# Two experts per tile: 256-row expert tiles made of two 128-row slots

## The chip, the cores and the metric

One core of a Trainium2 chip (trn2) runs the whole program. The metric is the device time of one execution in microseconds, median of several runs. Engines are named as in the profile: PE is TensorE's array, PEld its weight loads, DVE VectorE, ACT ScalarE, POOL GpSimd, SP SyncE. An engine's name with a "q" (PEldq, SPq) is its sequencer: it reads the instruction stream in order, does register arithmetic, waits on semaphores and hands matmuls or DMAs on. PEldq is the one sequencer of TensorE.

## The reference, cut to what matters

```
x = x + gnn(layernorm(x))          # 8 Euler steps, folded into powers of the adjacency matrix
y = layernorm(x)                   # 8192 tokens of 128 numbers
gates = top-2 of softmax(y @ router_w.T), normalised over the two
h = silu(y @ w1[e].T) * (y @ w3[e].T)        # 8 experts e, hidden width 341
out = x + sum over the token's 2 experts of gate * (h @ w2[e].T)
```

The reference computes all experts for all tokens. The kernel computes only the two chosen ones: 16,384 (token, expert) pairs.

## The kernel before, in words

All matmuls are done in float16 with each operand split into a high and a low part, so one product is three matmuls ("passes": hi*hi, hi*lo, lo*hi).

**First half.** Eight groups g of two batches (1024 tokens) run through the graph part, the second layer norm, the router logits and the top-2 choice. Each chosen (token, expert) pair gets a row in a DRAM buffer `slots` (`place`), in a region per expert; POOL scatters the rows with indirect DMAs (`scatter`, L507).

**Expert tiles.** `slots` is read in tiles of `SLOT` = 256 rows, each of one expert. The regions are rounded up to whole tiles, so `NTILES` = 71 tiles are always run (64 would hold the pairs alone). A table `tabi` in SBUF gives for each tile t its first row (`tabi[0:1, 0, t]`) and its expert (`tabi[0:1, 1, t]`). It is made in three parts by DVE (`table_counts`, `table_places`, `table_last_*`), brought to one partition by a small matmul (`table` on PE) and copied (`table_copy`): part 0 for tiles 0 to 39 after six groups, part 1 for 40 to 47, part 2 for 48 to 70 (`STARTS`). Parts 1 and 2 are made beside the first 16 tiles (`between`).

For each tile:

- SP (`load_tiles`) reads the tile's first row into a register (`value_load`, L418), waits until tile t-8 has left its input buffer, issues a DMA transpose of 256 rows into `XTf` (L421), then a plain DMA of the gates and destination rows into `XS` (L424). There are 8 buffers (`UNROLL`), so SP can be up to 8 tiles ahead. After its part 0 SP also writes padding rows behind each expert's region (L436, L437).
- PE `early` (L1603) loads the tile's expert number into a register. `front` (L1640 to L1642) makes the hidden layer before the activation: 3 chunks c by 2 weights (W1, W3) by 3 passes, 18 matmuls with 256 columns; the weight block is picked by the expert register (`bass.ds(e, 1)`). `back` (L1390 to L1392, inside `passes`) makes the output: 2 halves a of 128 rows by 3 chunks by 3 passes, 18 matmuls with 128 columns, with W2 picked by the register.
- ACT: Silu (L768; L761 in the first 16 tiles), the high part (L586), and the output scaled by the gate (L782, `y_out`). DVE: the product (L1342; L1327 in the first 16) and the low part (L1346; L1332). POOL puts the output rows into `ybuf` by indirect DMA (`put_tile`, L563).

The order on each engine is written by hand in `tiles_loop`. Tiles 0 to 15 ("narrow", `WIDE` = 16) use three PSUM banks and wait per chunk, since the last group's layer norm, router and tables are interleaved by `between(t)`. There PE does `early(t+2)`, `front(t+1)`, `back(t)`. From tile 16 on, tiles are "wide": two sets of banks, `front(t+2)`, `back(t)`, `early(t+3)`; steps 16 to 55 are a loop of 5 rounds of 8 tiles, the rest is unrolled. In the last 3 steps (`FIRST_SUM` = 68) and after them, ACT and DVE add the two expert outputs of each token to x (`sums`, `pair`, `combine`) from blocks that SP reads back (`load_y`, L455), and SP stores the result (L460).

The core of `front` and the addressing on which the prediction turns:

```
e = pe.snap(expert[u], min_val=0, max_val=E - 1)
for c in range(HC):
    for n, W in enumerate((W1, W3)):
        wp = lambda h: W[:, h, bass.ds(e, 1), c * P:(c + 1) * P].rearrange("p a h -> p (a h)")
        hi, lo = wp(0), wp(1)
        mm(o, hi, XTf[:, u, 0], start=True, stop=False)
        mm(o, hi, XTf[:, u, 1], start=False, stop=False)
        ins = mm(o, lo, XTf[:, u, 0], start=False, stop=True)
```

`wp(0)` and `wp(1)` each become one register instruction on PE's sequencer, ahead of the matmuls that use the address.

Of the kernel before, what the change touches and what calls it, by code (L numbers as in the profile page):

```python
# [35 lines left out]
P = 128  # L36
# [16 lines left out]
SLOT = 256  # L53
CAP = TOKENS + SLOT
NTILES = (2 * TOKENS + E * (SLOT - 1)) // SLOT
SPARES = NTILES - 2 * TOKENS // SLOT
# [8 lines left out]
FIRST_SUM = 68  # L65


def whole_tiles(groups):

    return (groups * 2 * TOKENS // NG - E * (SLOT - 1)) // SLOT // UNROLL * UNROLL  # L70

# [3 lines left out]
OLD = (2 * TOKENS // NG * (NG - 2) - STARTS[1] * SLOT + E * (SLOT - 1)) // SLOT + STARTS[2]  # L75
COLS = 2
NY = 8
# [75 lines left out]
def gnn_moe_kernel(nc, x, adj, adj_t, alpha, w_t, d, fc_w, fc_b, router_t, w1_t, w3_t, w2_t, c32, c16, pad, out):  # L153
    with ExitStack() as ctx:
# [112 lines left out]

        tab_width = NTILES + UNROLL + 1
        tabi = stage[:, 4 * HC * SLOT:4 * HC * SLOT + COLS * tab_width].bitcast(I32).rearrange("p (a t) -> p a t", a=COLS)
# [14 lines left out]
        XTf = carve(UNROLL * 2 * SLOT, F16, "p (r h s) -> p r h s", r=UNROLL, h=2)  # L284
        sil = stage[:, 0:2 * HC * SLOT].rearrange("p (r c s) -> p r c s", r=2, c=HC)
        hf = stage[:, 2 * HC * SLOT:4 * HC * SLOT].rearrange("p (r c s) -> p r c s", r=2, c=HC)
        Hh = carve(2 * 2 * HC * SLOT, F16, "p (r h c s) -> p r h c s", r=2, h=2, c=HC)
# [43 lines left out]
        def landed(t, u):  # L331

            return 16 * (t // UNROLL + 1) if isinstance(t, int) else 16 // UNROLL * (t - u) + 16
# [52 lines left out]
        def _(sp):  # L386
# [198 lines left out]
        def _(act):  # L585
# [149 lines left out]
            expert = [act.alloc_register(f"act_expert{u}") for u in range(UNROLL)]  # L735
# [20 lines left out]
            def silu(t, u):  # L756
                q = u % 2
                if narrow(t):
                    for c in range(HC):
                        act.wait_ge(s(f"h_done{c}"), t + 1)  # L760
                        nc.scalar.activation(sil[:, q, c], ps[:, c, 0:SLOT], ACT.Silu,  # L761
# [4 lines left out]
                else:  # L766
                    act.wait_ge(s(f"h_done{HC - 1}"), t + 1)
                    nc.scalar.activation(sil[:, q], banks(u)[:, :, 0:SLOT], ACT.Silu, scale=p2(-SW)).then_inc(s("sil"), 1)  # L768
# [5 lines left out]
            def y_out(t, u):  # L774
                e = act.snap(expert[u], min_val=0, max_val=E - 1)
# [5 lines left out]
                for a in range(2):  # L781
                    ins = nc.scalar.activation(Y[:, u % NY, a], ps[:, 4, a * D:(a + 1) * D], ACT.Identity,  # L782
                                               scale=XSf[:, u, a, bass.ds(e + 1, 1)])
# [17 lines left out]
        def _(dve):  # L801
# [393 lines left out]
            def table_counts(part, regions):  # L1195
# [7 lines left out]
                st.done(v.tensor_scalar(cum[:, part, 1:], cum[:, part, 1:], float(STARTS[part + 1] - STARTS[part]), None,  # L1203
# [67 lines left out]
            def table_copy(part):  # L1271

                a, b = STARTS[part], STARTS[part + 1]
                dve.wait_ge(s("tab_psum"), part + 1)
                v.tensor_copy(tabi[0:1, :, a:b],
                              psR[0:1, 3 * P:3 * P + COLS * (b - a)].rearrange("p (a t) -> p a t", a=COLS)).then_inc(s("table"), 1)
# [44 lines left out]
            def hidden(t, u):  # L1321
# [3 lines left out]
                def whole(c):  # L1325
                    dve.wait_ge(s(f"sil{c}"), t + 1)
                    v.scalar_tensor_tensor(hf[:, q, c], ps[:, c, SLOT:2 * SLOT], p2(-SW), sil[:, q, c],  # L1327
# [12 lines left out]
                else:  # L1340
                    dve.wait_ge(s("sil"), wide_count(t))
                    v.scalar_tensor_tensor(hf[:, q], banks(u)[:, :, SLOT:2 * SLOT], p2(-SW), sil[:, q],  # L1342
# [42 lines left out]
        def _(pe):  # L1385
# [160 lines left out]
            def table(part):  # L1546

                n = STARTS[part + 1] - STARTS[part]
# [151 lines left out]
```

## Time and profile before

| | before |
|---|---|
| median of 3 runs | 646.38 us (644.43 to 646.75) |
| the profiled execution's own time | 646.1 us |
| its span, first to last instruction | 644.3 us |
| granted TensorE clock, mean | 0.95 |
| PE busy | 556.6 us, 86% |
| DVE busy | 424.3 us, 66% |
| ACT busy | 353.0 us, 55% |
| POOL busy | 321.8 us, 50% |

Busy time of PE is the union of modelled matmul times, each longer than the time by which it delays the next one; the pitch from start to start is what a matmul costs. Sequencer instructions are not counted as busy: a stretch can read as 99% busy while the sequencer sets the pace. Tiles 0 to 15 lie in 341 to 415 us, tiles 16 to 70 in 415 to 609 us, the final sums after that.

### The profile page before, as it was taken

What the parts mean: (1) busy time and instruction counts of PE and PEld (TensorE: products, weight loads), DVE (VectorE), ACT (ScalarE), POOL (GpSimd) and SP (SyncE); (2) the same over time, 40 slices, a digit from 0 to 9 for tenths busy, and PEclk for the clock granted to TensorE, in tenths of its full rate; (3) what the DMA queues carried; (4) which work ended last, traced back from release to release, by engine and by line L of the source; (5) the groups of instructions that cost most, each with busy time, mean ns of one, the idle gap of its engine ahead of it and who ended that gap; (6) DMA issues with size and microseconds to landing.
All of it is one profiled execution on the core that took longest, in us unless ns stands there. A gap on an engine that the chain in (4) does not pass through costs nothing.

```text
span 644.3 us, 15714 instructions
## 1 busy us (share of the span) xinstructions
PE 556.6 (86%) x5061; PEld 411.9 (64%) x5062; DVE 424.3 (66%) x1390; ACT 353.0 (55%) x762; POOL 321.8 (50%) x360
## 2 busy tenths in 40 slices
PE   3989998997999999999979897789998799999700
PEld 1545574664767576666647786678887688888600
DVE  3976366676868677777648568846666366666664
ACT  2434247565463746465335687657676376777620
POOL 2100013273574757474742877647777466666600
PEclk9999999998999999999979989989999799999855
DMA  6452000310010111011114333423435443435688
GB/s 202 132 185 88 2 1 14 148 33 27 28 36 27 36 36 32 28 36 32 36 44 64 83 79 78 91 52 92 94 85 136 91 94 85 88 83 156 236 257 260
DMA packets 88117, 54.85 MB, mean 85 GB/s; under 512 B 63925, under 2 KB 80821, under 8 KB 86634
## 3 DMA queue, kind: packets, MB, share of 16 engines
q1 hardware_dynamic: 79418, 35.79, 22.4%
q0 software_dynamic: 8640, 18.30, 8.8%
q8 instruction: 34, 0.56, 0.4%
q14 instruction: 25, 0.20, 0.1%
HBM read 22.27 MB, written 24.58 MB: 73 GB/s over the span
## 4 chain that ended last, share of the span: by engine, by line
PE 59%; DVE 16%; POOL 8%; ACT 6%; issue 5%; DMA 3%; SPq 2%; DVEq 0%; ACTq 0%; POOLq 0%
PE ps L1390 13%; PE ps L1391 13%; PE ps L1392 13%; PE ps L1640 7%; PE ps L1642 6%; PE ps L1641 6%; POOL slots L507 4%; POOL rstd L528 2%; DVE stage L1327 1%; DMA B<-ybuf 1%; ACT xn L645 1%; DVE B L1332 1%; DVE gb L906 1%; DMA stage<-in_adj_t 1%; POOL rstd L496 1%
## 5 line engine op out<-in xcount | busy, mean ns | idle before, releaser
L563 POOL DMA_INDIRECT ybuf<-xu,B x142 | 141.7, 998 | 76.8 <-ACT xu L782 47.3
L507 POOL DMA_INDIRECT slots<-pay,idx x128 | 130.2, 1017 | 94.0 <-DVE idx L1088 59.9
L1640 PE MATMUL ps<-B,W 128*128 128x256 f16 x426 | 118.2, 278 | 22.4 <-DVE stage L1327 10.2
L1642 PE MATMUL ps<-B,W 128*128 128x256 f16 x426 | 118.0, 277 | 0.0
L1641 PE MATMUL ps<-B,W 128*128 128x256 f16 x426 | 117.8, 277 | 0.0
L1346 DVE TENSOR_TENSOR B<-stage,B 128x256 f16<-128x256 f32 x165 | 60.5, 422 | 51.4 <-ACT B L586 49.6
L1390 PE MATMUL ps<-W,B 128*128 x426 | 79.0, 224 | 2.0 <-ACT xu L782 2.0
L1391 PE MATMUL ps<-W,B 128*128 x426 | 78.7, 224 | 0.0
L1392 PE MATMUL ps<-W,B 128*128 x426 | 78.6, 223 | 0.0
L586 ACT ACTIVATE B<-stage 128x768 f16<-128x768 f32 (+2 forms) x104 | 65.4, 656 | 15.7 <-DVE stage L1327 10.7
L496 POOL TENSOR_TENSOR rstd<-var,mhalf 128x4 f32<-128x4 f32 x16 | 20.0, 1253 | 102.2 <-DVE var L821 102.0
L1342 DVE SCALAR_TENSOR_TENSOR stage<-ps,stage 128x768 f32<-128x768 f32 x55 | 52.7, 958 | 25.3 <-ACT stage L768 24.1
L768 ACT ACTIVATE stage<-ps 128x768 f32<-128x768 f32 x55 | 44.6, 811 | 40.7 <-PE ps L1642 39.6
L1640 PEld LDWEIGHTS ps<-B,W 128*128 x426 | 42.1, 99 | 37.0 <-issue 30.0
L586 ACT ACTIVATE zb<-ps 128x128 f16<-128x128 f32 (+1 forms) x128 | 28.3, 274 | 51.9 <-PE ps L1392 51.3
L782 ACT ACTIVATE xu<-ps,B 128x128 f32<-128x128 f32 x142 | 44.4, 363 | 21.5 <-PE ps L1392 20.5
L1390 PE MATMUL ps<-B,Xh 128*128 128x512 f16 x128 | 48.5, 379 | 2.9 <-DVE B L891 2.9
L971 DVE SCALAR_TENSOR_TENSOR X<-ps,X 128x128 f32<-128x128 f32 x64 | 18.5, 289 | 47.3 <-ACT zb L586 47.3
L1391 PE MATMUL ps<-B,Xh 128*128 128x512 f16 x128 | 48.5, 379 | 0.0
L1392 PE MATMUL ps<-B,Xh 128*128 128x512 f16 x128 | 48.5, 379 | 0.0
L1642 PEld LDWEIGHTS ps<-B,W 128*128 x426 | 42.2, 99 | 5.6
L1641 PEld LDWEIGHTS ps<-B,W 128*128 x426 | 42.3, 99 | 4.5
(245 smaller groups left out, 1403.7 us busy)
## 6 DMA issues: line engine op xcount, KB each, us to landing
X<-in_x SPq DMA_DIRECT2D x8, 512.0 KB, 4.1
out_rows<-X SPq DMA_DIRECT2D x8, 512.0 KB, 4.9
stage<-in_w_t SPq DMA_DIRECT2D x2, 1364.0 KB
ybuf<-xu,B POOLq DMA_INDIRECT x142
slots<-pay,idx POOLq DMA_INDIRECT x128, 2.4
gb<-ybuf SPq DMA_DIRECT2D x2, 1024.0 KB, 5.0
ub<-ybuf SPq DMA_DIRECT2D x2, 1024.0 KB, 7.5
zb<-ybuf SPq DMA_DIRECT2D x2, 1024.0 KB, 9.0
```

Of the source, the lines that this page charges most:

```text
L507: nc.gpsimd.indirect_dma_start(out=slots, out_offset=bass.IndirectOffsetOnAxis(ap=places[:, k, tt:tt + 1], axis=0), in_=rows[:, tt, :], in ...
L563: nc.gpsimd.indirect_dma_start(out=ybuf, out_offset=bass.IndirectOffsetOnAxis(ap=XS[:, u, a, 0:1], axis=0), in_=Y[:, u % NY, a, :], in_off ...
L586: copy = lambda o, i, sc=1.0: nc.scalar.activation(o, i, ACT.Copy, scale=sc)
L768: nc.scalar.activation(sil[:, q], banks(u)[:, :, 0:SLOT], ACT.Silu, scale=p2(-SW)).then_inc(s("sil"), 1)
L1342: v.scalar_tensor_tensor(hf[:, q], banks(u)[:, :, SLOT:2 * SLOT], p2(-SW), sil[:, q], ALU.mult, ALU.mult).then_inc(s("h_whole"), 1)
L1346: ins = v.tensor_tensor(Hh[:, q, 1, c], hf[:, q, c], Hh[:, q, 0, c], ALU.subtract)
L1390: mm(out_ap, lhs(0), rhs(0), start=first, stop=False)
L1391: mm(out_ap, lhs(0), rhs(1), start=False, stop=False)
L1392: return mm(out_ap, lhs(1), rhs(0), start=False, stop=last)
L1640: mm(o, hi, XTf[:, u, 0], start=True, stop=False)
L1641: mm(o, hi, XTf[:, u, 1], start=False, stop=False)
L1642: ins = mm(o, lo, XTf[:, u, 0], start=False, stop=True)
```

## The change

A tile keeps its 256 rows (`TILE`), but is now two slots of `SLOT` = 128 rows, each with its own expert and its own first row. Regions are rounded up to 128 rows, so 136 slots, 68 tiles, are always run, three fewer. `tabi` has an entry per slot. The parts become tiles 0 to 43, 44 to 51 and 52 to 67. `FIRST_SUM` is 65, `OLD` 60 instead of 63; the loop still covers steps 16 to 55. The activations on ACT and DVE keep their shapes. The rows of padding and of the dummy region shrink with `SLOT`.

```diff
-SLOT = 256
+SLOT = 128
+TILE = 2 * SLOT
...
-NTILES = (2 * TOKENS + E * (SLOT - 1)) // SLOT
+NTILES = -(-((2 * TOKENS + E * (SLOT - 1)) // SLOT) // 2)
...
-FIRST_SUM = 68
+FIRST_SUM = 65
...
+        def slot_expert(t, a):
+
+            pair = tabi[0:1, 1, 2 * t:2 * t + 2] if isinstance(t, int) else \
+                tabi[0:1, 1].rearrange("p (t a) -> p t a", a=2)[:, bass.ds(t, 1)].rearrange("p t a -> p (t a)")
+            return pair[:, a:a + 1]
...
-            return 16 * (t // UNROLL + 1) if isinstance(t, int) else 16 // UNROLL * (t - u) + 16
+            return 32 * (t // UNROLL + 1) if isinstance(t, int) else 32 // UNROLL * (t - u) + 32
...
-                    r = sp.value_load(tabi[0:1, 0, t:t + 1], min_val=0, max_val=ROWS - SLOT)
+                    row = [sp.value_load(tabi[0:1, 0, n:n + 1], min_val=0, max_val=ROWS - SLOT) for n in (2 * t, 2 * t + 1)]
                     if t >= UNROLL:
                         sp.wait_ge(s("h_done2"), t - UNROLL + 1)
-                    sp.dma_start_transpose(XTf[:, u], slots.bitcast(F16)[bass.ds(r, SLOT), 0:2 * D]).then_inc(s(f"xt{u}"), 16)
+                    for a in range(2):
+                        sp.dma_start_transpose(XTf[:, u, :, a * SLOT:(a + 1) * SLOT],
+                                               slots.bitcast(F16)[bass.ds(row[a], SLOT), 0:2 * D]).then_inc(s(f"xt{u}"), 16)
                     if t >= UNROLL:
                         sp.wait_ge(s(f"put{u % NY}"), 32 * ((t - UNROLL) // NY + 1))
-                    sp.dma_start(XS[:, u], slots[bass.ds(r, SLOT), D:].rearrange("(a p) w -> p a w", a=2)).then_inc(s(f"xs{u}"), 16)
+                    for a in range(2):
+                        sp.dma_start(XS[:, u, a], slots[bass.ds(row[a], SLOT), D:]).then_inc(s(f"xs{u}"), 16)
...
             def expert_of(t, u):
-                act.reg_load(expert[u], tabi[0:1, 1, t:t + 1] if isinstance(t, int) else tabi[0:1, 1, bass.ds(t, 1)])
+                for a in range(2):
+                    act.reg_load(expert[u][a], slot_expert(t, a))
...
             def early(t, u):
 
-                pe.reg_load(expert[u], tabi[0:1, 1, t:t + 1] if isinstance(t, int) else tabi[0:1, 1, bass.ds(t, 1)])
+                for a in range(2):
+                    pe.reg_load(expert[u][a], slot_expert(t, a))
...
                     for n, W in enumerate((W1, W3)):
-                        wp = lambda h: W[:, h, bass.ds(e, 1), c * P:(c + 1) * P].rearrange("p a h -> p (a h)")
-                        o = (ps[:, c] if narrow(t) else banks(u)[:, c])[:, n * SLOT:(n + 1) * SLOT]
-                        hi, lo = wp(0), wp(1)
-                        mm(o, hi, XTf[:, u, 0], start=True, stop=False)
-                        mm(o, hi, XTf[:, u, 1], start=False, stop=False)
-                        ins = mm(o, lo, XTf[:, u, 0], start=False, stop=True)
+                        for a in range(2):
+                            wp = lambda h: W[:, h, bass.ds(e[a], 1), c * P:(c + 1) * P].rearrange("p a h -> p (a h)")
+                            o = (ps[:, c] if narrow(t) else banks(u)[:, c])[:, n * TILE + a * SLOT:n * TILE + (a + 1) * SLOT]
+                            rows = lambda h: XTf[:, u, h, a * SLOT:(a + 1) * SLOT]
+                            hi, lo = wp(0), wp(1)
+                            mm(o, hi, rows(0), start=True, stop=False)
+                            mm(o, hi, rows(1), start=False, stop=False)
+                            ins = mm(o, lo, rows(0), start=False, stop=True)
...
                 for a in range(2):
                     o = ps[:, 4, a * D:(a + 1) * D]
                     for c in range(HC):
-                        wp = lambda h: W2[:, h, bass.ds(e, 1), c, :].rearrange("p a d -> p (a d)")
+                        wp = lambda h: W2[:, h, bass.ds(e[a], 1), c, :].rearrange("p a d -> p (a d)")
```

How the instructions stand on PE and SP, before and now. A row is one instruction with its line, its output and inputs, and the shape of its output (partitions x columns); ISA and REGISTER_ALU are register instructions of the sequencer (address arithmetic), TENSOR_LOAD reads a number from SBUF into a register. Lines 1640, 1641, 1642 of before are 1657, 1658, 1659 now; 1390, 1391, 1392 are 1404, 1405, 1406; 1603 is 1618; 421 and 424 are 432 and 437.

PE, in a tile of the loop, from the load of the expert number to the first W1 and W3 products of chunk 0 in `front`, before:

```order
L1603 ISA
L1603 TENSOR_LOAD stage
L1626 ISA
L1632 REGISTER_ALU
L1640 ISA
L1640 MATMUL ps<-B,W 128x256
L1641 MATMUL ps<-B,W 128x256
L1642 ISA
L1642 MATMUL ps<-B,W 128x256
L1640 REGISTER_ALU
L1640 MATMUL ps<-B,W 128x256
L1641 MATMUL ps<-B,W 128x256
```

and now (the second pair of ISA belongs to the second slot; the W3 products follow in the same way with REGISTER_ALU):

```order
L1618 ISA
L1618 TENSOR_LOAD stage
L1618 ISA
L1618 TENSOR_LOAD stage
L1641 ISA
L1647 REGISTER_ALU
L1657 ISA
L1657 MATMUL ps<-B,W 128x128
L1658 MATMUL ps<-B,W 128x128
L1659 ISA
L1659 MATMUL ps<-B,W 128x128
L1657 ISA
```

Each matmul of 256 columns has become two of 128, and each register instruction two: a `front` has 24 instead of 12 of these, a tile two loads instead of one.

PE, in `back` of a tile of the loop, from the last chunk of the first half on, before: the second half uses the addresses of the first again and has no register instruction.

```order
L1390 ISA
L1390 MATMUL ps<-W,B 128x128
L1391 ISA
L1391 MATMUL ps<-W,B 128x128
L1392 MATMUL ps<-W,B 128x128
L1390 MATMUL ps<-W,B 128x128
L1391 MATMUL ps<-W,B 128x128
L1392 MATMUL ps<-W,B 128x128
```

and now:

```order
L1404 ISA
L1404 MATMUL ps<-W,B 128x128
L1405 ISA
L1405 MATMUL ps<-W,B 128x128
L1406 MATMUL ps<-W,B 128x128
L1404 ISA
L1404 MATMUL ps<-W,B 128x128
L1405 ISA
L1405 MATMUL ps<-W,B 128x128
L1406 MATMUL ps<-W,B 128x128
```

A `back` has 12 register instructions instead of 6.

SP, one tile of `load_tiles`, before:

```order
L418 TENSOR_LOAD stage
L418 ISA x2
L421 ISA
L421 DMA_TRANSPOSE B<-slots 128x2x256
L424 ISA
L424 DMA B<-slots 128x2x9
```

and now:

```order
L428 TENSOR_LOAD stage
L428 ISA x2
L428 TENSOR_LOAD stage
L428 ISA x2
L432 ISA
L432 DMA_TRANSPOSE B<-slots 128x2x128
L432 ISA
L432 DMA_TRANSPOSE B<-slots 128x2x128
L437 ISA
L437 DMA B<-slots 128x9
L437 ISA
L437 DMA B<-slots 128x9
```

Each load, transpose and plain DMA of a tile stands twice, the transposes with half the columns.

## Rows read from the trace of the kernel before

**Rows 1.** The page, the chain that ended last: shares of the span by engine.

```profile
PE 59%; DVE 16%; POOL 8%; ACT 6%; issue 5%; DMA 3%; SPq 2%; DVEq 0%; ACTq 0%; POOLq 0%
```

**Rows 2.** Timeline of PE, first matmul of tiles 42, 49, 50 [idle <-releaser].

```profile
511.35 0.28 PE L1640 MATMUL ps<-B,W 128*128 128x256 f16 x1
...
533.47 0.28 PE L1640 MATMUL ps<-B,W 128*128 128x256 f16 x1
...
537.00 0.28 PE L1640 MATMUL ps<-B,W 128*128 128x256 f16 x1 [0.39 <-issue]
```

**Rows 3.** Timeline of PE, a `back` ends and a `front` begins: start, us, engine, line.

```profile
523.70 0.22 PE L1391 MATMUL ps<-W,B 128*128 x1
523.75 0.22 PE L1392 MATMUL ps<-W,B 128*128 x1
523.98 0.28 PE L1640 MATMUL ps<-B,W 128*128 128x256 f16 x1
524.09 0.27 PE L1641 MATMUL ps<-B,W 128*128 128x256 f16 x1
```

**Rows 4.** Instructions by line, 520.72 to 523.86 us: count, ns min/median/max, first and last start.

```profile
L1640 PEldq FUSED_REGOPS  x3: 46/46/46, 520.7 to 521.7; - x3
L1642 PEldq ALU_OP  x3: 32/32/32, 521.1 to 522.1; - x3
L1648 PEldq FUSED_REGOPS  x1: 41/41/41, 522.2 to 522.2; - x1
L1390 PEldq FUSED_REGOPS  x3: 46/46/46, 522.4 to 522.9; - x3
L1391 PEldq FUSED_REGOPS  x3: 46/46/46, 522.5 to 523.0; - x3
L1603 PEldq FUSED_REGOPS  x1: 46/46/46, 523.2 to 523.2; - x1
L1603 PEldq TENSOR_LOAD <-stage x1: 355/355/355, 523.3 to 523.3; - x1
L1626 PEldq MOVE  x1: 29/29/29, 523.7 to 523.7; - x1
```

**Rows 5.** Timeline of PE, first matmul of tiles 0, 1, 5, 16, 17 [idle <-releaser].

```profile
341.40 0.27 PE L1640 MATMUL ps<-B,W 128*128 128x256 f16 x1
...
349.83 0.27 PE L1640 MATMUL ps<-B,W 128*128 128x256 f16 x1
...
370.76 0.28 PE L1640 MATMUL ps<-B,W 128*128 128x256 f16 x1 [3.30 <-DVE stage L1327]
...
415.16 0.28 PE L1640 MATMUL ps<-B,W 128*128 128x256 f16 x1 [1.64 <-DVE stage L1327]
...
421.49 0.28 PE L1640 MATMUL ps<-B,W 128*128 128x256 f16 x1 [3.00 <-DVE stage L1275]
```

**Rows 6.** Chain in order of time: the transpose of tile 40, until its landing.

```profile
499.00 3.32 DMA B<-slots
```

**Rows 7.** Timeline of PE, end: tile 70's `front`, first and last matmul of its `back`.

```profile
600.60 0.28 PE L1640 MATMUL ps<-B,W 128*128 128x256 f16 x1
...
607.27 0.29 PE L1390 MATMUL ps<-W,B 128*128 x1 [1.01 <-ACT xu L782]
...
609.08 0.31 PE L1392 MATMUL ps<-W,B 128*128 x1
```

**Rows 8.** Timeline of SP: the last padding write, then two tiles issued without a wait.

```profile
497.72 0.52 SPq L437 DMA_DIRECT2D slots<-in_pad  x1
499.00 1.25 SPq L421 DMA_TRANSPOSE B<-slots  x1
500.45 0.42 SPq L424 DMA_DIRECT2D B<-slots  x1
501.59 1.21 SPq L421 DMA_TRANSPOSE B<-slots  x1
```

**Rows 9.** Chain in order of time, a matmul of 256 columns at the lower clock.

```profile
423.12 0.21 PE ps L1640
```

More of the change, by code:

```diff
@@ L733, in _ @@
                 body(g)
-            expert = [act.alloc_register(f"act_expert{u}") for u in range(UNROLL)]
+            expert = [[act.alloc_register(f"act_expert{u}_{a}") for a in range(2)] for u in range(UNROLL)]
             def expert_of(t, u):
-                act.reg_load(expert[u], tabi[0:1, 1, t:t + 1] if isinstance(t, int) else tabi[0:1, 1, bass.ds(t, 1)])
+                for a in range(2):
+                    act.reg_load(expert[u][a], slot_expert(t, a))
             act.wait_ge(s("table"), 1)
@@ L760, in silu @@
                         act.wait_ge(s(f"h_done{c}"), t + 1)
-                        nc.scalar.activation(sil[:, q, c], ps[:, c, 0:SLOT], ACT.Silu,
+                        nc.scalar.activation(sil[:, q, c], ps[:, c, 0:TILE], ACT.Silu,
                                              scale=p2(-SW)).then_inc(s(f"sil{c}"), 1)
@@ L767, in silu @@
                     act.wait_ge(s(f"h_done{HC - 1}"), t + 1)
-                    nc.scalar.activation(sil[:, q], banks(u)[:, :, 0:SLOT], ACT.Silu, scale=p2(-SW)).then_inc(s("sil"), 1)
+                    nc.scalar.activation(sil[:, q], banks(u)[:, :, 0:TILE], ACT.Silu, scale=p2(-SW)).then_inc(s("sil"), 1)
             def hidden_hi(t, u):
@@ L774, in y_out @@
             def y_out(t, u):
-                e = act.snap(expert[u], min_val=0, max_val=E - 1)
+                e = [act.snap(expert[u][a], min_val=0, max_val=E - 1) for a in range(2)]
                 act.wait_ge(s("y_done"), t + 1)
@@ L1202, in table_counts @@
                 st.wait()
-                st.done(v.tensor_scalar(cum[:, part, 1:], cum[:, part, 1:], float(STARTS[part + 1] - STARTS[part]), None,
+                st.done(v.tensor_scalar(cum[:, part, 1:], cum[:, part, 1:], float(2 * (STARTS[part + 1] - STARTS[part])), None,
                                         ALU.min))
@@ L1271, in table_copy @@
             def table_copy(part):
-                a, b = STARTS[part], STARTS[part + 1]
+                a, b = 2 * STARTS[part], 2 * STARTS[part + 1]
                 dve.wait_ge(s("tab_psum"), part + 1)
                 v.tensor_copy(tabi[0:1, :, a:b],
-                              psR[0:1, 3 * P:3 * P + COLS * (b - a)].rearrange("p (a t) -> p a t", a=COLS)).then_inc(s("table"), 1)
+                              psR[0:1, TAB:TAB + COLS * (b - a)].rearrange("p (a t) -> p a t", a=COLS)).then_inc(s("table"), 1)
             def table_first():
@@ L1546, in table @@
             def table(part):
-                n = STARTS[part + 1] - STARTS[part]
+                n = 2 * (STARTS[part + 1] - STARTS[part])
                 pe.wait_ge(s("tab_rows"), part + 1)
@@ L1597, in _ @@
                 body(g)
-            expert = [pe.alloc_register(f"expert{u}") for u in range(UNROLL)]
+            expert = [[pe.alloc_register(f"expert{u}_{a}") for a in range(2)] for u in range(UNROLL)]
             def early(t, u):
-                pe.reg_load(expert[u], tabi[0:1, 1, t:t + 1] if isinstance(t, int) else tabi[0:1, 1, bass.ds(t, 1)])
+                for a in range(2):
+                    pe.reg_load(expert[u][a], slot_expert(t, a))
             def between(t):
@@ L1624, in front @@
             def front(t, u):
-                e = pe.snap(expert[u], min_val=0, max_val=E - 1)
+                e = [pe.snap(expert[u][a], min_val=0, max_val=E - 1) for a in range(2)]
                 pe.wait_ge(s(f"xt{u}"), landed(t, u))
@@ L1647, in back @@
                 q = u % 2
-                e = pe.snap(expert[u], min_val=0, max_val=E - 1)
+                e = [pe.snap(expert[u][a], min_val=0, max_val=E - 1) for a in range(2)]
                 pe.wait_ge(s("h_parts"), t + 1)
```

29 lines of the change are left out of this document (16 added, 13 removed).

## Prediction

> **What bounds the kernel now.** I read the chain that ended last: PE holds 59% of it [rows 1]. Of the stretch that the change touches, 341 to 609 us, the wide tiles are the larger part [rows 5, 7], so I asked for their pace: from the first matmul of tile 42 to that of tile 49 are 22.12 us, 3.16 us a tile, with no wait among them; every eighth tile takes 3.53, since the loop's branch comes in [rows 2]. That looks like a full array, but it is not quite. A matmul of 256 columns delays the next by 0.11 us, one of 128 by 0.055 [rows 3]; 18 of the first and 18 of the second need 2.96 us. After the last matmul of a `back` the next `front` starts 0.23 us later instead of 0.055 [rows 3].
>
> The missing part is seen one level up, in the sequencer [rows 4]. In one tile it starts the 12 register instructions of `front` at 520.7 and is through with them at 522.2: 0.12 us apiece, although each is booked with 32 or 46 ns. Two instructions (L1648 and a semaphore wait) take 0.2 us. The six of `back` go from 522.4 to 523.0, again 0.12 us apiece, whether one matmul stands between two of them or two. The eleven matmuls behind the last of them cost the sequencer hardly anything: at 523.2 it is at the next register instruction, and the load of the next expert number begins at 523.3. It ends after 0.36 us, the move follows at 523.7, and the next `front` starts at 523.9 in the sequencer, 523.98 in the array [rows 3]. The sum, 1.5 + 0.2 + 0.8 + 0.7 = 3.2 us, is the pace of 3.16 up to rounding. So a wide tile is bound by PE's sequencer, and the array follows it by a narrow margin (2.96 against 3.16). That is the reading on which the forecast rests.
>
> In tiles 0 to 15 the array also has the last group's matmuls, and the waits on DVE at L1327 [rows 5] say that DVE's chain (tables, product, low part) decides there. From tile 1 to tile 16 are 65.33 us, 4.36 us a tile.
>
> **The change part by part.** The sum is made against the profiled execution: 644.3 us of span, 646.1 us in all, 0.3 below the median of 646.38.
>
> *Three tiles fewer.* At 3.16 us each this is 9.5 us, if nothing else changed. Padding writes and the dummy region get smaller too; no one waits for the latter.
>
> *The split of `front`'s matmuls.* 36 of 128 columns instead of 18 of 256: the pitch is proportional to the columns, so the array needs the same 2.96 to 3.0 us a tile. Nothing.
>
> *Register instructions on PE.* `front` has 24 instead of 12, `back` 12 instead of 6, in the same rhythm of one and two matmuls between them. 18 more at 0.12 us are 2.16 us a tile. They are on the path: the sequencer is already the slower of the two. The bounds: at least 18 times their booked 32 to 46 ns, 0.7 us; at most 18 times 0.125, 2.25 us. I take 0.12 because it is the spacing measured in both `front` and `back`, in the same code.
>
> *The second load of an expert number.* One more register instruction and one more load with what follows, 0.1 + 0.4 = 0.5 us in the wide tiles [rows 4]. Bounds: 0.5, and nothing at all if the two loads overlapped, for which no row speaks; I take 0.5.
>
> So a wide tile takes 3.16 + 2.16 + 0.5 = 5.82 us of sequencer time, and the array, with 3.0 us of work, waits for it. ACT, DVE and POOL keep their work per tile, and each got through it in 3.16 us; they now have slack.
>
> *Wide tiles.* Before, from tile 16's first matmul to tile 70's: 600.60 - 415.16 = 185.4 us [rows 5, 7]. Now 16 to 17: 6.33 us before [rows 5], the chain through `front`, ACT, DVE and the last table; its `front` grows from 18 x 0.11 to 24 x 0.12, by 0.9, so 7.2. Then 50 tiles (17 to 67) at 5.82, 291.0, and five branches at 0.37, 1.8. Together 300.0 us, 114.6 more. Before's wait at tile 40, whose transpose is issued at 499.00, behind the padding writes on SP, and lands 3.32 us later [rows 6, 8], is gone in this sum: 8 tiles of buffer are 47 us now.
>
> *Narrow tiles.* The sequencer needs 24 and 12 register instructions (4.3 us), two loads at 0.36 with their gaps, and four small ones (0.4): 5.5 us. That is more than the 4.36 of DVE's chain, so DVE waits instead. 15 tiles at 5.5 are 82.5; one of them has more already (the wait of 3.30 us before tile 5 [rows 5] and 3.3 of work), 1.1 us; and about 1.0 where the last group's matmuls don't overlap. 84.6 against 65.3: 19.3 more. Tile 0's `front` adds 0.9.
>
> *SP.* Before, 2.59 us from one transpose to the next without a wait: load and its arithmetic 0.7, transpose 1.21 to 1.25, a gap of 0.2, plain DMA 0.42 [rows 8]. Now two loads (1.25), two transposes, two plain DMAs (0.8) and gaps (0.4). What half a transpose costs to issue no row shows. Bounds: half, 0.61, and the same, 1.21. With the plain DMA's 0.4 as the fixed part and the rest halved it is 0.81, which I take. That gives 4.05 us a tile (3.65 to 4.85): more than 3.16, so before's pace could not be held, but less than 5.82. PE is the cover; if PE were fast, SP would be late next (a rival below). The transposes' bytes are the same.
>
> *Tables, ACT's registers.* The table matmuls and DVE's steps have twice the entries in the same number of instructions, and DVE has slack in that stretch. ACT's second load and registers, under 1 us a tile, hide in a period of 5.82. Nothing.
>
> *End.* From tile 70's first matmul to the last matmul of its `back` were 8.5 us [rows 7]; the longer `front` adds 0.9. The sums behind it are the same chain.
>
> Sum: 0.9 + 19.3 + 114.6 + 0.9 = 135.7 us. 646.1 + 135.7 = **782 us**.
>
> A rule that would make it worse: the Trainium skill ("TensorE: Matmul & The Clock Gate", section "Wait — 56ns, not 53.3ns?") says that with hardware decoding off the sequencer spends about 62 ns on each matmul, which bounds the pace once the array's work on one is shorter. By it the 18 added matmuls would cost 1.1 us a tile more, and the sum would be 858. The eleven matmuls that pass between 523.0 and 523.2 [rows 4] say that matmuls are cheap here.
>
> **Rivals.**
>
> 1. *Register instructions hide.* If what I read as sequencer time were back-pressure of a full queue, the split would be free, and only the three tiles would count: 646.1 - 9.5 = 637 us. For it: the booked 46 ns, and the array is 94% occupied. Against: the spacing is 0.12 also where the array has just run dry. It decides if all that is added costs less than 9.5 / 68 = 0.14 us a tile. 3%.
> 2. *SP sets the pace instead.* Given rival 1's cheap registers, SP at 4.05 us a tile falls behind. At 415 us, with tile 16 begun, at most tile 23 is issued; the other 44 at 4.05, 10.2 us of padding writes (8 at 1.28, [rows 8]) and 3.3 to land [rows 6] let tile 67 start at 606.7. PE at its old pace would reach it at 591.1 (600.6 less 9.5), so SP is 15.6 late: 637 + 16 = 652 us. At 4.85 it is 51 late, 687 us; at 3.65 it hardly lags. For it: SP's pace before had only 0.6 us a tile in hand. Against: PE's own pace of 5.82. 4%.
> 3. *The clock falls.* PE's array works about half of the time now. At the lower level a matmul of 256 columns takes 0.21 us [rows 9], so 54 of 128 take 5.8 us: just the sequencer's time. With queue overlap I put 0.2 us a wide tile and 3 us for the last group on top: 782 + 10 + 5 + 3 = 800 us, with 5 for narrow tiles. Without overlap a tile is `front` 3.8 + `back` 1.9 + 1.4 = 7.1 us, and the time near 860, which needs the lower level throughout. For it: an array that is busy half of the time. Against: nothing between two tiles leaves it idle for much over 1 us. 12%.
> 4. *Matmuls cost the sequencer too.* Eleven of them pass in at most 0.2 us [rows 4], 0.02 each. 18 more a tile would be 0.36 us, 24 us over 68 tiles: 806 us. For it: a matmul has to be read by someone. Against: the spacing doesn't grow where two stand between instead of one. 2%. (By the page's figure above it would be 858.)
>
> **How the numbers follow.** Forecast 79%, rivals 3, 4, 12 and 2%. What two executions can tell apart is about 0.5%. The range reaches down to 748: the second load free (0.5 x 68 = 34 us less) with all else as summed. It reaches up to 820: the clock's case with some loss, or 0.13 instead of 0.12 for each instruction (12 us) and longer loads. Slower: the forecast, rivals 3 and 4 and nearly all of rival 2, 96%; 1% for no change, at rival 2's near end, where SP's lag just eats the three tiles; faster 3%, rival 1.
>
> **What the profile after would show.** First matmul to first matmul of wide tiles 5.8 us apart; FUSED_REGOPS and ALU_OP on PE's sequencer still 0.12 us apart; matmuls of 128 columns in twos and threes with idle of "issue" between them; PE busy under 70% in the wide stretch; SP waiting for PE, each transpose issued in 0.6 to 1.2 us; POOL waiting more for ACT. Wrong if tiles come every 3.2 us (rival 1), if PE waits for "DMA B<-slots" tile after tile (rival 2), or if the granted clock is at the lower level for long stretches (rival 3).

## The result, and the profile after

The changed kernel takes 786.95 us (median of 4 runs, 785.97 to 787.8), the kernel before on the same chip 646.03. The ratio is 1.2185, 95% interval 1.2165 to 1.2206: slower by 22%. The prediction said 782. The profiled execution took 787.8 us, its span is 786.0, so the span grew by 141.7 us against the 135.7 that the sum gave.

The page of the changed kernel, busy time by engine and then the chain that ended last:

```profile
PE 655.0 (83%) x6177; PEld 473.9 (60%) x6178; DVE 420.2 (53%) x1378; ACT 343.7 (44%) x750; POOL 319.8 (41%) x354
...
PE 60%; DVE 14%; issue 10%; ACT 8%; POOL 5%; DMA 2%; SPq 0%; ACTq 0%; DVEq 0%; POOLq 0%
```

PE's share of the chain hardly moved, 60% for 59% [rows 1]; what grew is "issue", 10% for 5%, time in which the array waits for nothing that the profile shows. PE's busy time rose by 98 us although its columns of work fell with the three tiles. Both mean the same: the array was handed its matmuls late, and each modelled matmul time of 0.22 us bridges the gap to the next one. The place to read is once more the pace from tile to tile.

Timeline of PE in the changed kernel, first matmul of tiles 46 to 50 (start us, us, engine, line, operands; in brackets the idle time before and its releaser), as [rows 2] of before:

```profile
617.09 0.23 PE L1657 MATMUL ps<-B,W 128*128 128x128 f16 x1 [0.98 <-DVE stage L1356]
...
622.93 0.23 PE L1657 MATMUL ps<-B,W 128*128 128x128 f16 x1 [0.98 <-DVE stage L1356]
...
628.77 0.23 PE L1657 MATMUL ps<-B,W 128*128 128x128 f16 x1 [1.00 <-DVE stage L1356]
...
634.62 0.23 PE L1657 MATMUL ps<-B,W 128*128 128x128 f16 x1 [0.99 <-DVE stage L1356]
...
640.89 0.23 PE L1657 MATMUL ps<-B,W 128*128 128x128 f16 x1 [1.44 <-issue]
```

A wide tile takes 5.84 us (17.53 / 3), one with the loop's branch 6.27. The forecast was 5.82. The releaser "DVE stage" is no cause: at every eighth tile, with the branch before it, the same wait is longer and called "issue", and with the same work on DVE a tile passes in 2.97 us when PE has fewer register instructions (the same for the kernel before, below). PE's sequencer shows what it is. Its instructions by line in the changed kernel, one tile from 563.9 to 569.8 us (count, ns min/median/max, first and last start), as [rows 4] of before:

```profile
L1657 PEldq FUSED_REGOPS  x6: 46/46/46, 564.0 to 566.2; - x6
L1657 PEldq ALU_OP  x6: 32/32/32, 564.5 to 566.7; - x6
...
L1659 PEldq FUSED_REGOPS  x6: 46/46/46, 564.1 to 566.4; - x6
L1659 PEldq ALU_OP  x6: 32/32/32, 564.6 to 566.8; - x6
...
L1665 PEldq FUSED_REGOPS  x1: 38/38/38, 566.9 to 566.9; - x1
...
L1404 PEldq FUSED_REGOPS  x6: 46/46/46, 567.1 to 568.4; - x6
L1405 PEldq FUSED_REGOPS  x6: 46/46/46, 567.3 to 568.6; - x6
...
L1618 PEldq FUSED_REGOPS  x2: 46/58/69, 568.7 to 569.2; - x2
L1618 PEldq TENSOR_LOAD <-stage x2: 297/300/302, 568.8 to 569.3; - x2
```

24 register instructions of `front` from 564.0 to 566.8, 12 of `back` from 567.1 to 568.6, on average 0.12 to 0.13 us from one to the next (0.112 and 0.124 mostly, at most 0.17) although each is booked with 32 or 46 ns, then the two loads. There is no gap in which this sequencer waits: its time is the tile's time.

SP in the changed kernel, two tiles (timeline, "SPq" rows; x2 is two DMAs issued one after the other), and its transposes and plain DMAs over the whole run by line, as [rows 8] of before:

```profile
611.73 2.50 SPq L432 DMA_TRANSPOSE B<-slots  x2
614.43 0.96 SPq L437 DMA_DIRECT2D B<-slots  x2
616.67 2.50 SPq L432 DMA_TRANSPOSE B<-slots  x2
619.38 0.96 SPq L437 DMA_DIRECT2D B<-slots  x2
```

```profile
L432 SPq DMA_TRANSPOSE B<-slots x136: 1167/1190/2336, 337.6 to 714.5; - x136
...
L437 SPq DMA_DIRECT2D B<-slots x136: 332/342/1422, 340.4 to 716.5; - x136
```

A transpose of 128 rows takes 1.19 us to issue, one of 256 rows took 1.21 to 1.25 [rows 8]. The price is by the piece, and I had put 0.81. SP's round of a tile is 4.94 us (616.67 - 611.73), not 4.05. It lies under PE's 5.84, so it cost nothing here, but by 0.9 us and not by the 1.8 that I saw.

### The profile page after: what moved, and what is told of

Read it like the earlier page. It is cut to its first block, busy times and chain, and to the rows that moved or that the text cites. A ratio compares the mean times of both kernels' runs of the same rounds, so it can differ in the third digit from the quotient of the medians.

```text
span 786.0 us, 19792 instructions
## 1 busy us (share of the span) xinstructions
PE 655.0 (83%) x6177; PEld 473.9 (60%) x6178; DVE 420.2 (53%) x1378; ACT 343.7 (44%) x750; POOL 319.8 (41%) x354
## 4 chain that ended last, share of the span: by engine, by line
PE 60%; DVE 14%; issue 10%; ACT 8%; POOL 5%; DMA 2%; SPq 0%; ACTq 0%; DVEq 0%; POOLq 0%
PE ps L1657 13%; PE ps L1405 11%; PE ps L1404 11%; PE ps L1406 10%; PE ps L1659 8%; PE ps L1658 6%; DVE stage L1356 5%; ACT stage L782 5%; POOL slots L520 3%; POOL rstd L541 1%; DMA B<-ybuf 1%; DVE gb L920 1%; ACT xn L658 1%; DMA stage<-in_adj_t 1%; POOL rstd L509 1%
## 5 line engine op out<-in xcount | busy, mean ns | idle before, releaser
L1657 PE MATMUL ps<-B,W 128*128 128x128 f16 x816 | 184.7, 229 | 61.5 <-DVE stage L1356 35.5
L1659 PE MATMUL ps<-B,W 128*128 128x128 f16 x816 | 184.7, 229 | 0.0
L1658 PE MATMUL ps<-B,W 128*128 128x128 f16 x816 | 182.2, 226 | 0.0
L1657 PEld LDWEIGHTS ps<-B,W 128*128 x816 | 81.0, 99 | 89.9 <-issue 72.6
L1356 DVE SCALAR_TENSOR_TENSOR stage<-ps,stage 128x768 f32<-128x768 f32 x52 | 49.8, 958 | 125.2 <-ACT stage L782 125.2
L782 ACT ACTIVATE stage<-ps 128x768 f32<-128x768 f32 x52 | 42.2, 811 | 139.6 <-PE ps L1659 139.6
L1404 PE MATMUL ps<-W,B 128*128 x408 | 93.4, 231 | 9.1 <-ACT xu L796 2.0
L1360 DVE TENSOR_TENSOR B<-stage,B 128x256 f16<-128x256 f32 x156 | 57.0, 421 | 76.8 <-ACT B L599 72.3
L1405 PE MATMUL ps<-W,B 128*128 x408 | 93.3, 231 | 0.2
L1406 PE MATMUL ps<-W,B 128*128 x408 | 90.2, 224 | 0.0
L1659 PEld LDWEIGHTS ps<-B,W 128*128 x816 | 81.3, 100 | 8.2 <-issue 0.3
L1658 PEld LDWEIGHTS ps<-B,W 128*128 x816 | 82.4, 101 | 0.0
L796 ACT ACTIVATE xu<-ps,B 128x128 f32<-128x128 f32 x136 | 42.6, 364 | 66.0 <-PE ps L1406 65.9
L599 ACT ACTIVATE B<-stage 128x768 f16<-128x768 f32 (+2 forms) x101 | 62.3, 647 | 3.9 <-DVE stage L1341 3.3
L1404 PEld LDWEIGHTS ps<-W,B 128*128 128x128 f16 x408 | 40.1, 98 | 23.2 <-issue 18.2
```

The costliest lines, as they stand in the source:

```text
L599: copy = lambda o, i, sc=1.0: nc.scalar.activation(o, i, ACT.Copy, scale=sc)
L782: nc.scalar.activation(sil[:, q], banks(u)[:, :, 0:TILE], ACT.Silu, scale=p2(-SW)).then_inc(s("sil"), 1)
L1356: v.scalar_tensor_tensor(hf[:, q], banks(u)[:, :, TILE:2 * TILE], p2(-SW), sil[:, q], ALU.mult, ALU.mult).then_inc(s("h_whole"), 1)
L1360: ins = v.tensor_tensor(Hh[:, q, 1, c], hf[:, q, c], Hh[:, q, 0, c], ALU.subtract)
L1404: mm(out_ap, lhs(0), rhs(0), start=first, stop=False)
L1405: mm(out_ap, lhs(0), rhs(1), start=False, stop=False)
```

## The experiments

All ratios are to the kernel before, run beside each experiment on the same chip. Its medians were 645.58 us for the first four experiments, 646.29 for the next four and 645.94 for the last two.

### The split of the matmuls alone

The kernel before; its 18 `front` matmuls of 256 columns are 36 of 128, with the register instructions as they were.

```diff
...
-                        mm(o, hi, XTf[:, u, 0], start=True, stop=False)
...
+                        for a in range(2):
+                            o = (ps[:, c] if narrow(t) else banks(u)[:, c])[:, n * SLOT + a * P:n * SLOT + (a + 1) * P]
+                            rows = lambda h: XTf[:, u, h, a * P:(a + 1) * P]
+                            hi, lo = wp(0), wp(1)
+                            mm(o, hi, rows(0), start=True, stop=False)
...
```

> The kernel before with one edit: each matmul of 256 columns in front is made as two of 128 columns, one behind the other, with the same weight address, so the sequencer has its 12 register instructions as before and the array the same columns. Sequencer theory (an address costs 0.12 us, a matmul next to nothing): no change, 643 to 650 us, tiles still 3.16 us apart. Rival 'small matmuls are dear' (0.02 us of sequencer for each of the 18 more): 670 us. With 62 ns for each, as the Trainium skill has it for decoding in microcode (page 'TensorE: Matmul & The Clock Gate', section 'Wait — 56ns, not 53.3ns?'): 725 us.

Measured: 647.37 us, 1.0021 (1.0005 to 1.0037). 1,278 more matmuls cost 1.4 us by the ratio and 1.8 by the medians, 0.02 to 0.03 us a tile. Timeline of PE in it, the fourth and the last matmul of one tile's 54:

```profile
545.66 0.22 PE L1642 MATMUL ps<-B,W 128*128 128x128 f16 x1
...
548.45 0.22 PE L1392 MATMUL ps<-W,B 128*128 x1
```

These are 50 steps of 0.056 us without a pause, and two of them are 0.112 for the 0.109 of one matmul of 256 columns: the array takes nearly as long as before. In the same stretch the sequencer also works off its register instructions, so handing a matmul on costs it next to nothing.

### The registers alone

The kernel before with 71 tiles and its SP, and PE with the changed kernel's two registers and its split matmuls: 24 and 12 register instructions and two loads a tile. Both registers hold the same expert. The edit, in part:

```diff
-            expert = [pe.alloc_register(f"expert{u}") for u in range(UNROLL)]
+            expert = [[pe.alloc_register(f"expert{u}_{a}") for a in range(2)] for u in range(UNROLL)]
...
-                e = pe.snap(expert[u], min_val=0, max_val=E - 1)
+                e = [pe.snap(expert[u][a], min_val=0, max_val=E - 1) for a in range(2)]
...
```

> PE's part of the change alone: 71 tiles of one expert as before, SP as before, but PE loads the expert number twice into two registers and takes the addresses of each half from its own, so 24 + 12 register instructions and two loads a tile. Sequencer theory: each wide tile 5.84 us as in the changed kernel, the time that of the changed kernel plus three tiles: 787 + 17.5 = 804 us (798 to 810). If SP's two transposes were what slows the changed kernel, this one would stay near 646 us.

Measured: 798.41 us, 1.2352 (1.2311 to 1.2393). PE's part alone brings all of the loss, with the columns, the tables, the tile count and SP as before; the split within it costs nothing to speak of (the run above). Timeline of PE in it, first matmul of tiles 46 and 47:

```profile
613.08 0.23 PE L1643 MATMUL ps<-B,W 128*128 128x128 f16 x1 [0.88 <-DVE stage L1342]
...
618.78 0.23 PE L1643 MATMUL ps<-B,W 128*128 128x128 f16 x1 [0.88 <-DVE stage L1342]
```

5.70 us a tile, 0.14 less than in the changed kernel. There the two loads need an address instruction each (L1618 above, x2); here both use one.

### SP's part alone

The kernel before with SP's two loads, two half transposes and two plain DMAs a tile, PE as it was.

```diff
...
-                    sp.dma_start_transpose(XTf[:, u], slots.bitcast(F16)[bass.ds(r, SLOT), 0:2 * D]).then_inc(s(f"xt{u}"), 16)
+                    for a in range(2):
+                        sp.dma_start_transpose(XTf[:, u, :, a * P:(a + 1) * P],
+                                               slots.bitcast(F16)[bass.ds(row[a] + a * P, P), 0:2 * D]).then_inc(s(f"xt{u}"), 16)
...
```

> SP's part of the change alone: 71 tiles of one expert as before, PE as before, but SP reads the row twice, and issues two transposes of 128 rows and two plain DMAs a tile. The transposes of the changed kernel were issued in 1.19 us each, as long as those of twice the size, so SP needs 4.8 us a tile. Theory: PE now waits for SP; from tile 23 at 415 us on, 47 tiles x 4.8 + 10 + 3 us end 53 us later than before: about 700 us (685 to 710). If SP's issues overlapped or were hidden by the 8 buffers: 646 us. If they cost only half each as I had assumed: 665 us.

Measured: 757.76 us, 1.1717 (1.1675 to 1.1758), 58 us above what I expected. SP's part costs 112 us by itself, PE's 153. Waits of PE in this run, by line and releaser (us in total, times, longest):

```profile
PE ps L1643 <- DMA B<-slots: 98.2, 48, 12.9
```

Timeline of SP in it, three tiles, the third with a slow issue:

```profile
644.38 2.50 SPq L422 DMA_TRANSPOSE B<-slots  x2
647.08 0.95 SPq L427 DMA_DIRECT2D B<-slots  x2
649.30 2.51 SPq L422 DMA_TRANSPOSE B<-slots  x2
652.00 0.95 SPq L427 DMA_DIRECT2D B<-slots  x2
654.24 2.51 SPq L422 DMA_TRANSPOSE B<-slots  x2
656.94 1.75 SPq L427 DMA_DIRECT2D B<-slots  x2
```

4.93 us a tile (654.24 - 644.38 over 2), and now and then an issue that takes 0.4 to 1.3 us longer, 13 of 284. From its first transpose at 335.5 us to its last pair at 709.3 SP had no wait for a buffer: 70 rounds of 4.95 are 346, the slow issues 12, the padding writes 11, the rest small. The price of a half transpose was right in my 685 to 710; what was wrong above all is the start. I let SP have 8 tiles of lead when tile 16 begins; at 4.95 a round against PE's 4.36 in the narrow tiles it has none. At 415 us it issues tile 15 and not tile 23, which is 40 of the 58 us, and tile 16 is already 9 us late (424.40 for 415.16). The rest is the round of 4.95 for 4.8 and the slow issues.

### The changed kernel with one expert register

The changed kernel, in which PE uses the first slot's expert for both, so that it has 18 register instructions and one load a tile. This leaves the second slot's own expert out.

```diff
-                e = [pe.snap(expert[u][a], min_val=0, max_val=E - 1) for a in range(2)]
+                e = [pe.snap(expert[u][0], min_val=0, max_val=E - 1)] * 2
```

> The changed kernel, but PE takes the expert of the first slot for both (left out: the second slot's own expert, where it differs; PE's second load and half of its register instructions). SP, ACT and the 68 tiles as changed. Sequencer theory: PE is back at 3.16 us a tile, and SP at 4.8 us a tile is the next limit, rival 2 of the prediction at its upper end: 687 to 700 us. If registers were not the cause: 787 us. If SP did not limit: 637 us.

Measured: 743.79 us, 1.1521 (1.1478 to 1.1563); 44 us above what I expected, and for the same reason: PE waits 95.2 us for "DMA B<-slots" in 46 places. Taking PE's cost away uncovers SP's.

### The changed kernel with fewer address instructions

The next run asks whether this floor is SP's for any PE. Nothing is left out here: the address of a block is worked out once, ahead of the matmuls, in a form that fits one register instruction. The constants are the byte addresses of W1 and W3 in it.

```diff
+                    for W in (W1, W3):
+                        for a in range(2):
+                            for h in range(2):
+                                ap = W[:, h, bass.ds(e[a], 1), c * P:(c + 1) * P].rearrange("p a h -> p (a h)")
+                                pe.lower_val(ap.offset * 2 + (97054 if W is W1 else 109342))
...
+                for a in range(2):
+                    for c in range(HC):
+                        for h in range(2):
+                            pe.lower_ap(W2[:, h, bass.ds(e[a], 1), c, :].rearrange("p a d -> p (a d)"))
```

> The changed kernel (68 tiles, two experts in a tile, its SP unchanged), but the address of a weight or activation tile is worked out in one step ahead, so that TensorE's sequencer has 15 register instructions for a tile in place of 36 (9 before the front matmuls, 6 before the back ones). Registers as the only limit: 5.84 - 21 x 0.118 = 3.36 us a tile, 787 - 67 x 2.4 = 630 us or so. SP as the second limit, right behind (in the run with SP's part alone its round took 5.32 us on average, 4.95 without its slow issues): no better than the run in which both slots took one expert, 744 us; range 738 to 752. If it falls between, at 700 or so, SP's round isn't what held the two runs of the first batch.

Measured: 745.27 us, 1.1517 (1.144 to 1.1594), 1.5 us from the run above with a PE that works with both experts. Its PE waits 97.5 us for "DMA B<-slots", 45 times. So the floor is SP's. (The 5.32 us that this expectation gives for SP's round also holds the padding writes; without them and the slow issues it is 4.95.)

### The same for the kernel before

```diff
+                    for W in (W1, W3):
+                        for h in range(2):
+                            ap = W[:, h, bass.ds(e, 1), c * P:(c + 1) * P].rearrange("p a h -> p (a h)")
+                            pe.lower_val(ap.offset * 2 + (97054 if W is W1 else 109342))
...
+                for c in range(HC):
+                    for h in range(2):
+                        pe.lower_ap(W2[:, h, bass.ds(e, 1), c, :].rearrange("p a d -> p (a d)"))
```

> The kernel before with the same one-step addresses: 9 register instructions a tile in place of 18. Sequencer theory: 3.16 us a tile becomes what the 54 matmuls need by themselves (36 x 0.055 + 9 small rows of 0.11, some 2.96 us), and the branch every eighth tile shows less: 646 - 54 wide tiles x 0.2 to 0.24 = 632 to 636 us. If the sequencer doesn't bind the kernel before (array or VectorE's stage does), 646 +- 2.

Measured: 639.52 us, 0.9886 (0.9819 to 0.9952). The pace is what was expected; the gain is 3.5 us short of the least expected. Timeline of PE in it, first matmul of tiles 40, 46 and 47:

```profile
501.89 0.39 PE L1644 MATMUL ps<-B,W 128*128 128x256 f16 x1 [9.53 <-DMA B<-slots]
...
522.46 0.27 PE L1644 MATMUL ps<-B,W 128*128 128x256 f16 x1
...
525.43 0.27 PE L1644 MATMUL ps<-B,W 128*128 128x256 f16 x1
```

A wide tile takes 2.97 us, the array's own 18 x 0.11 + 18 x 0.055, and the next `front` follows without a pause. (A tile has 36 matmuls here; the expectation counts 54, those of the changed kernel, and comes to the same time.) The sequencer, which went from one instruction to the next without a pause before, now stands still twice in a tile (steps of 0.53 us from 522.90 and 0.62 from 523.83). That settles the main reading of the prediction: the kernel before was bound by its sequencer, by 0.19 us a tile. But tile 40 still comes at 501.89 (502.55 before), since its transpose stands on SP behind the padding writes. All but 0.7 us of what PE wins ahead of it, it waits there. The rest of the gain comes behind it: tile 70 starts at 594.25 for 600.60 [rows 7], 6.4 us earlier, and that is the run's gain.

### A second load alone

The kernel before with a second load of the expert number a tile, used by `back`.

```diff
...
-                pe.reg_load(expert[u], tabi[0:1, 1, t:t + 1] if isinstance(t, int) else tabi[0:1, 1, bass.ds(t, 1)])
+                for a in range(2):
+                    pe.reg_load(expert[u][a], tabi[0:1, 1, t:t + 1] if isinstance(t, int) else tabi[0:1, 1, bass.ds(t, 1)])
...
```

> The kernel before, TensorE's sequencer with a second load of a register a tile (the back matmuls take the second one), nothing else. A load costs TensorE's queue 0.3 us and what stands with it 0.12 to 0.15: 0.46 us x 71 = +33 us, 675 to 680. If a load overlaps the matmuls queued ahead of it: 646 to 650.

Measured: 657.35 us, 1.0152 (1.0082 to 1.0223): +11 and not +33. Timeline of PE in it, first matmul of tiles 46 and 47, and the loads by line in one tile:

```profile
528.51 0.28 PE L1641 MATMUL ps<-B,W 128*128 128x256 f16 x1 [0.33 <-issue]
...
532.03 0.28 PE L1641 MATMUL ps<-B,W 128*128 128x256 f16 x1 [0.37 <-issue]
```

```profile
L1604 PEldq TENSOR_LOAD <-stage x2: 299/303/307, 513.2 to 513.5; - x2
L1604 PEldq FUSED_REGOPS  x1: 46/46/46, 513.1 to 513.1; - x1
```

The wide tile takes 3.50 us, 0.34 more: the second load starts 0.36 us behind the first and shares its address instruction. 54 wide tiles make 18 us of it, the narrow tiles hide it, and 8.6 us come back at tile 40, which is no longer late: a PE that is slower than SP does not see the padding writes. The loads don't overlap. My 33 us had 0.46 for the 0.34 of a load without its own address instruction, charged it to the narrow tiles too, and left the pause out.

### The registers with fewer instructions

The run with the registers alone again, 36 register instructions turned into 15.

```diff
-                e = pe.snap(expert[u], min_val=0, max_val=E - 1)
+                e = [pe.snap(expert[u][a], min_val=0, max_val=E - 1) for a in range(2)]
...
+                                pe.lower_val(ap.offset * 2 + (97054 if W is W1 else 109342))
```

> TensorE's part of the change alone (71 tiles, two registers, two loads, SP as before: 798 us with 36 register instructions) with 15 of them in place of 36. If each costs 0.12 us: 798 - 71 x 21 x 0.118 = 622, but the matmuls bind before that at 2.96 us a tile, and two loads stand by themselves: 640 to 665, likeliest 652. If the count of registers isn't the cost and the second register's dependence is: above 700.

Measured: 662.36 us, 1.0236 (1.0167 to 1.0304). From 798 to 662 by 21 fewer register instructions a tile: the wide tile goes from 5.70 to about 3.56 us. Its instructions by line in one tile, 512.9 to 516.4 us:

```profile
L1641 PEldq FUSED_REGOPS  x6: 60/74/74, 512.9 to 513.6; - x6
...
L1663 PEldq FUSED_REGOPS  x6: 74/74/74, 514.1 to 514.7; - x6
```

The fuller form of the instruction is booked with 74 ns in place of 46 and takes 0.13 us in place of 0.12: the six of L1663 start within 0.66 us, five steps of 0.132. So two or three steps of arithmetic in one instruction cost nearly what one step costs. 36 at 0.12 less 15 at 0.13 are 2.4 us a tile, of which 2.1 show; between groups of these instructions the sequencer's steps are 0.18 to 0.24 us long, and why was not tried. The second register by itself is not what costs: that would have left the time above 700. Two registers with two loads and 71 tiles then stand 2.4% behind before.

### The padding writes spread out

The kernel before, and the one with one-step addresses, with SP's eight padding writes one at a time after every third tile from tile 16 on. They need the final counts, and DVE's copy of these starts at 408.2 us, 80 us before SP came to them.

```diff
-            load_tiles(0, STARTS[1])
+            load_tiles(0, WIDE + 1)
             sp.wait_ge(s("pad_st"), 16)
             sp.wait_ge(s("regions"), 1)
             for e in range(E):
                 row = sp.value_load(padrow[0:1, e:e + 1], min_val=0, max_val=DUMMY - SLOT)
                 sp.dma_start(slots[bass.ds(row, SLOT), :], pad[e * SLOT:(e + 1) * SLOT, :]).then_inc(s("pad_st"), 16)
+                load_tiles(WIDE + 1 + 3 * e, min(WIDE + 4 + 3 * e, STARTS[1]))
```

> The kernel before, whose SP writes its eight padding blocks one at a time after every third tile from tile 16 to 37, while it has 8 tiles of lead and waits for buffers, instead of all at once ahead of tile 40 (9.65 us in one piece; first matmuls of tiles 40 and 41 come 6.1 and 2.5 us late against 3.16). If that block is what makes the pause: -8 us, 637 to 640. If SP then has too little room (2.59 + 1.2/3 = 3.0 us a tile against TensorE's 3.16) and the pause only moves: 644 to 648.

Measured: 637.28 us, 0.9873 (0.9852 to 0.9893). Timeline of PE in it, first matmul of tiles 40 and 41, 3.13 us apart:

```profile
495.87 0.28 PE L1640 MATMUL ps<-B,W 128*128 128x256 f16 x1
...
499.00 0.28 PE L1640 MATMUL ps<-B,W 128*128 128x256 f16 x1
```

> The same with the one-step addresses of TensorE (639.5 us without the spread writes, its pause there 9.7 + 2.5 us). If both parts add up: 628 to 632. SP's 3.0 us a tile stands against TensorE's 2.97 here, so that some of the pause may come back as waits for the transposes: up to 636.

Measured: 630.56 us, 0.976 (0.9738 to 0.9782). Both parts add up to 15.4 us, the fastest version of this study, 20% under the changed kernel. One tile before tile 40, tile 38, still came 1.4 us late.

## Why the prediction was right, point by point

The terms were 6.0 us too small in all (141.7 for 135.7): 1.6 in the narrow tiles, 2.4 in the wide ones, 1.5 at the end, and 0.6 in what tile 0 does. No large error hides another.

- **What bounds the kernel: right.** Fewer register instructions alone gave 2.97 us a tile, more of them alone gave 5.70. A wide tile grew by 2.68 us. 2.54 of it are there with the registers alone; less 0.34 for the second load that leaves 2.20 for 18 instructions, 0.122 apiece, their spacing and not their booked time.
- **The split: nothing, right.** 1.4 to 1.8 us measured.
- **The second load: 0.5 us, about right.** 0.34 for the load and 0.14 for its address instruction: 0.48. The pause at tile 40, which a slower PE gives back, was in the sum; it was left out in what I expected of the run with the second load.
- **Wide tiles: 300.0, measured 302.4** (437.51 to 739.88). Timeline of PE in the changed kernel, first matmul of tiles 0, 1, 16, 17 and 67, as [rows 5, 7]:

```profile
342.96 0.23 PE L1657 MATMUL ps<-B,W 128*128 128x128 f16 x1
...
351.28 0.22 PE L1657 MATMUL ps<-B,W 128*128 128x128 f16 x1
...
437.51 0.23 PE L1657 MATMUL ps<-B,W 128*128 128x128 f16 x1 [0.94 <-issue]
...
445.49 0.29 PE L1657 MATMUL ps<-B,W 128*128 128x128 f16 x1 [2.79 <-DVE stage L1289]
...
739.88 0.23 PE L1657 MATMUL ps<-B,W 128*128 128x128 f16 x1 [0.77 <-issue]
```

 Tile 16 to 17 is 7.98 for the 7.2 of the sum; the rest is the loop's first round, in which the tiles from 19 to 25 take 5.96 to 6.40 us each. Busy times by window of the changed kernel (window, length, then PE, PEld, DVE, ACT and POOL busy with their counts, the granted clock, DMA share, GB/s): the whole wide stretch, three of these slow tiles, and a later stretch at the lower clock, inside tile 34.

```profile
445.00:740.00 295.00, 240.64 (x2702) 194.92 (x2702) 101.88 (x199) 108.04 (x200) 116.02 (x113) 0.96 0.27 65
456.70:474.70 18.00, 14.48 (x162) 11.31 (x162) 6.16 (x12) 6.58 (x13) 8.48 (x9) 1.00 0.28 62
546.50:549.90 3.40, 3.35 (x32) 3.35 (x33) 1.09 (x3) 0.11 (x1) 2.72 (x3) 0.50 0.30 77
```

 So the clock is not what slows them: tiles 19 to 21 are slow at the full clock, and tile 34 takes 5.86 us with the clock halved for 3.4 of them. What slows the first round stays open.
- **Narrow tiles: 84.6, measured 86.2** (351.28 to 437.51). Most take 5.7 to 6.0 us instead of 5.5, as in the run with the registers alone (86.1), so it is PE's part that was sized a little low.
- **Tile 0: mis-sized.** From tile 0 to tile 1 it is 8.32 us, 8.43 before, not 0.9 more. Tile 0 itself starts 1.6 us later (342.96 for 341.40), but it starts anywhere from 340.7 to 344.1 in these runs, also where SP or the addresses alone were changed. What moves it stays open.
- **The end: +0.9, measured +2.4.** The stretch from the last tile's first matmul to the end went from 43.7 to 46.1 us. 2.1 of it lie between that matmul and the last of the last `back` (10.6 us for 8.5). Timeline of PE, first matmuls of the last three `back`s in the changed kernel, then of the first two of them in the kernel before (the third is in [rows 7]):

```profile
743.15 0.23 PE L1404 MATMUL ps<-W,B 128*128 x1
...
745.84 0.23 PE L1404 MATMUL ps<-W,B 128*128 x1 [1.01 <-ACT xu L796]
...
748.69 0.29 PE L1404 MATMUL ps<-W,B 128*128 x1 [1.01 <-ACT xu L796]
```

```profile
602.58 0.22 PE L1390 MATMUL ps<-W,B 128*128 x1
...
604.82 0.23 PE L1390 MATMUL ps<-W,B 128*128 x1 [1.01 <-ACT xu L782]
```

 `front` grew by 1.3 us and not by 0.9 (3.27 for 1.98), and the sum forgot that two more `back`s with 12 register instructions stand behind it, 0.4 us longer each (2.69 and 2.85 for 2.24 and 2.45). The last `back` takes 1.8 us in both kernels: its matmuls start 0.107 us apart, twice the 0.055 of [rows 3], at the lower level of the clock, 1.2 GHz. There the array sets the pace, and the register instructions hide.
- **SP: the mis-sized term.** "What half a transpose costs to issue no row shows [...] it is 0.81, which I take": 1.19 measured, next to the upper bound of 1.21. Its round of 4.05 is 4.94, and beyond the transposes 0.13 lies in loads and gaps. The forecast didn't suffer, since PE's 5.84 covers either. Rival 2 did: with SP as the only limit the time is 745 us (changed tiles) to 758 (71 tiles), not 652 to 687. So PE's part and SP's part each cost over 110 us alone, and the smaller one hides under the larger.
- **Rival 1 (registers hide): fell** by the run with the registers alone.
- **Rival 3 (the clock): did not come.** The mean granted clock is 0.95 as before. The array works half of the time, but no part of a wide tile leaves it idle for much over 1 us (the brackets above). (Its 5.8 us for 54 matmuls of 128 columns is 5.7 by its own 0.21.)
- **Rival 4, and the rule of the Trainium skill: fell.** 18 more matmuls a tile cost 0.02 to 0.03 us, and in that run 51 of them start 0.056 us apart. By the 62 ns that the Trainium skill ("TensorE: Matmul & The Clock Gate", section "Wait — 56ns, not 53.3ns?") gives for each matmul with hardware decoding off, the 18 would cost 1.1 us a tile, 79 us, an estimate. The measurement decides against that price here. The page gives it for decoding off alone, and whether it is off here no run shows.
- **One sign was wrong:** I expected PE's busy share under 70% in the wide stretch. It is 82% (240.64 of 295 us), because a matmul is booked with 0.22 us however late the next one comes. The pace and the sequencer's rows carry the reading; the busy share does not.

## What to carry to other kernels

A sequencer can set the pace of an engine whose array reads 98% busy, as in the kernel before (90.56 us of the 92 from 508 to 600): compare the pitch of the matmuls with the time from one tile to the next, and cost each address that hangs on a register at the spacing of such instructions, not at their booked time. Before tiles are cut finer to save padding (9.5 us here), count what is paid by the piece on each queue, the DMA queue too, for the second such price can be hidden by the first. A pause on another queue limits what a faster engine can win: it had to be moved before all of the 2.97 us pace showed.

## What the runs showed of the hardware

- Issuing a DMA transpose costs SP nearly the same for 128 rows as for 256: 1.19 us (median of 136 in the changed kernel) against 1.216 (71 in the kernel before).
- A register instruction on PE's sequencer takes 0.12 us from start to start (in the changed kernel mostly 0.112 for an ALU_OP, booked at 32 ns, and 0.124 for a FUSED_REGOPS, booked at 46); one with more arithmetic in it takes 0.13 us, booked at 74 ns (the registers with fewer instructions).
- A load of a number into a register of PE takes 0.36 us from start to start, booked at 0.30, and two of them don't overlap (the run with the second load).
- Two matmuls of 128 columns take the array 0.112 us, one of 256 takes 0.109 (the run with the split, the kernel before).
- About one DMA issue in twenty on SP takes 0.4 to 1.3 us longer than its like (13 of 284 in the run with SP's part alone). What causes it wasn't tried.
